# Edge records of a message-passing kernel taken apart for two batches at once, at the end of each pair

**Trace summary.** One profiled execution on the slowest core, in us unless ns is written; L12 is line 12 of the kernel. 1 busy time (PEld: TensorE's weight loads), 2 busy tenths in 40 slices (PEclk: granted clock), 3 DMA queues, 4 the chain that ended last, 5 costly groups with the idle time before them and its releaser, 6 DMA issues.

```text
span 3532.2 us, 86877 instructions
## 1 busy us (share of the span) xinstructions
PE 3032.1 (86%) x18620; PEld 2370.3 (67%) x18620; DVE 3133.7 (89%) x6632; ACT 2889.1 (82%) x10552; POOL 2343.4 (66%) x2242
## 2 busy tenths in 40 slices
PE   4699976777774778999999999999999999999977
PEld 4477743333334767888777877777787787778764
DVE  7699999999983446999999999999999999999978
ACT  5255569999994667999999999999999999999975
POOL 4011137777775777777777777777777777777760
PEclk9988977777777999999999999999999999999998
DMA  3011111111116666666666666666666666666671
GB/s 146 1 49 49 49 39 47 46 47 46 47 48 188 180 180 177 173 177 173 173 170 172 173 173 173 173 173 173 168 172 169 174 171 168 173 172 170 172 134 21
DMA packets 272736, 466.26 MB, mean 132 GB/s; under 512 B 156777, under 2 KB 181821, under 8 KB 272317
## 3 DMA queue, kind: packets, MB, share of 16 engines
q0 software_dynamic: 122496, 419.30, 43.7%
q1 hardware_dynamic: 149949, 44.44, 5.4%
HBM read 414.61 MB, written 48.97 MB: 131 GB/s over the span
## 4 chain that ended last, share of the span: by engine, by line
PE 29%; DVE 25%; issue 24%; DVEq 9%; POOL 8%; DMA 4%; SPq 1%; POOLq 1%; ACT 0%; ACTq 0%
PE psum L1518 6%; DVEq L1172 6%; POOL space L622 5%; DVE space L1237 5%; PE psum L1519 4%; PE psum L1521 3%; DMA space<-node_table,space 3%; PE psum L1555 3%; DVE space L1250 2%; DVE space L1176 2%; POOL edge_table L609 2%; PE psum L1427 2%; DVE space L954 2%; DVE space L1182 2%; DVE space L1222 1%
## 5 line engine op out<-in xcount | busy, mean ns | idle before, releaser
L622 POOL DMA_INDIRECT space<-node_table,space x1712 | 1810.3, 1057 | 575.1 <-issue 470.4
L1518 PE MATMUL psum<-space 128*128 128x192 f32 x3424 | 915.2, 350 | 203.8 <-DVE space L1193 203.4
L855 ACT ACTIVATE space<-psum,space 128x64 f32<-128x64 f32 x3136 | 708.6, 402 | 160.8 <-PE psum L1555 123.2
L1519 PE MATMUL psum<-space 128*128 128x160 f32 x3424 | 756.6, 303 | 0.0
L1518 PEld LDWEIGHTS psum<-space 128*128 128x128 f32 x3424 | 534.0, 195 | 292.8 <-DVE space L1176 194.2
L755 ACT ACTIVATE space<-space 128x160 f32<-128x160 f32 x1712 | 604.2, 455 | 142.0 <-DMA space<-node_table,space 119.0
L1521 PE MATMUL psum<-space 128*128 128x96 f32 x3424 | 620.7, 264 | 0.0
L1519 PEld LDWEIGHTS psum<-space 128*128 128x128 f32 x3424 | 616.1, 194 | 0.0
L1521 PEld LDWEIGHTS psum<-space 128*128 128x128 f32 x3424 | 568.9, 194 | 0.0
L769 ACT ACTIVATE space<-iota,space 128x128 f32<-128x128 f32 x1712 | 553.5, 419 | 0.0
L609 POOL DMA_INDIRECT edge_table<-xall x404 | 437.4, 1083 | 145.3 <-issue 125.3
(11 more groups left out here) (242 smaller groups left out, 5171.1 us busy)
## 6 DMA issues: line engine op xcount, KB each, us to landing
space<-node_table,space POOLq DMA_INDIRECT x1712
node_table<-space SPq DMA_DIRECT2D x48, 224.0 KB
edge_table<-space SPq DMA_DIRECT2D x8, 888.0 KB, 19.7
space<-edge_table SPq DMA_DIRECT2D x428, 16.0 KB
edge_table<-xall POOLq DMA_INDIRECT x404, 2.4
space<-in_x_dram SPq DMA_DIRECT2D x49, 80.0 KB, 1.9
xall<-in_x_dram SPq DMA_DIRECT2D x1, 3840.0 KB
out_dram<-space SPq DMA_DIRECT2D x49, 66.2 KB
```

Source lines behind the costliest of these rows:

```text
L622: g.indirect_dma_start(out=feat[r][:, j, :], out_offset=None, in_=nodes, in_offset=bass.IndirectOffsetOnAxis(ap=col_of[r][:, j:j + 1].bitc ...
L855: last = a.activation(prod_ss[h][:, :, n2 * (BANK // S) + k], psum[:, n % SRING, k * S:(k + 1) * S], ACT.Copy, scale=agg0[p][:, at:at + 1])
L1518: t.matmul(to, hot[r][:, j, :], feat[r][:, j, 0:SUMS], start=(n == 0), stop=False, skip_group_check=True)
L1519: t.matmul(to[:, 0:D], hot[r][:, j, :], feat[r][:, j, DIST_AT:DIST_AT + D], start=False, stop=False, skip_group_check=True)
```

**Old kernel.**

| | before |
|---|---|
| time, median of 3 | 3549.37 us (3548.85 to 3554.71) |
| profiled execution | 3534.0 us, span 3532.2 us |
| PE busy | 3032.1 us (86%) |
| DVE busy | 3133.7 us (89%), 6632 instructions |
| ACT busy | 2889.1 us (82%), 10552 instructions |
| POOL busy | 2343.4 us (66%), 2242 instructions |
| DMA | 466.26 MB, mean 132 GB/s |

**Reference program.**

```python
xj = node_features[col]                       # one gather per edge
s = xj[:, :64]; v = xj[:, 64:].reshape(e, 32, 3)
m0 = s @ Wm_ss * dist * INV8 + jnp.einsum('eui,ei->eu', v, r_vec) @ Wm_vv * (INV_SQRT3 * INV_SQRT32)
m1 = (s @ Wm_sv)[:, :, None] * r_vec[:, None, :] * INV8 + jnp.einsum('eui,uw->ewi', v, Wm_vs) * dist[:, :, None] * INV_SQRT32
m0 = m0 + s @ Lm_s * INV8
m1 = m1 + jnp.einsum('eui,uw->ewi', v, Lm_v) * INV_SQRT32
agg = jax.ops.segment_sum(jnp.concatenate([m0, m1.reshape(e, 96)], axis=-1), row, num_segments=n)
a0 = agg[:, :64]; a1 = agg[:, 64:].reshape(n, 32, 3)
u0 = jnp.einsum('nu,nv,uvw->nw', xs, a0, Wu_ss) * INV64 + jnp.einsum('nui,nvi,uvw->nw', xv, a1, Wu_vv) * (INV_SQRT3 * INV32)
u1 = jnp.einsum('nu,nvi,uvw->nwi', xs, a1, Wu_sv) * INV_SQRT2048 + jnp.einsum('nui,nv,uvw->nwi', xv, a0, Wu_vs) * INV_SQRT2048
u0 = u0 + xs @ Lu_s * INV8; u1 = u1 + jnp.einsum('nui,uw->nwi', xv, Lu_v) * INV_SQRT32
x = _layernorm(x + node_features + concat(u0, u1))
```

**Patch.** The small buffers of the records, attributes, columns and negated rows are carved in pairs, each buffer of before being one half of a pair. `merge` and `negate_rows` take a pair in one instruction of twice the width. VectorE's merge of batches q + 3 and q + 4 stands at the end of odd batch q, and in the update behind its slot; it waits until ScalarE and VectorE have read the attributes of batch q, where the merge of before waited for batch q - 1. ScalarE's negation stands behind every odd batch. `s_merged` and `s_row` count pairs, and the waits of SyncE, GpSimd and ScalarE for them are renumbered.

```diff
--- before.py
+++ after.py
@@ -275,12 +275,16 @@
 
         carve_g = carve_from(space[:, :], 0, SORT_WORDS + REGION - KEPT)
         sums = carve_g([NB, SUMS])
-        raw = [carve_g([LANE * REC]) for _ in range(RING)]
-        parts = [w.bitcast(BF16).rearrange("p (j w) -> p j w", w=PARTS) for w in raw]
-        attr_of = [carve_g([LANE, 4]) for _ in range(RING)]
-        minus_row = [carve_g([LANE]) for _ in range(RING)]
+        raw_two = [carve_g([2 * LANE * REC]) for _ in range(RING // 2)]
+        raw = [raw_two[r // 2][:, r % 2 * LANE * REC:(r % 2 + 1) * LANE * REC] for r in range(RING)]
+        parts_two = [w.bitcast(BF16).rearrange("p (j w) -> p j w", w=PARTS) for w in raw_two]
+        attr_two = [carve_g([2 * LANE, 4]) for _ in range(RING // 2)]
+        attr_of = [attr_two[r // 2][:, r % 2 * LANE:(r % 2 + 1) * LANE, :] for r in range(RING)]
+        minus_two = [carve_g([2 * LANE]) for _ in range(RING // 2)]
+        minus_row = [minus_two[r // 2][:, r % 2 * LANE:(r % 2 + 1) * LANE] for r in range(RING)]
         row_off = [carve_g([LANE, P]) for _ in range(2)]
-        col_of = [carve_g([LANE], I32) for _ in range(RING)]
+        col_two = [carve_g([2 * LANE], I32) for _ in range(RING // 2)]
+        col_of = [col_two[r // 2][:, r % 2 * LANE:(r % 2 + 1) * LANE] for r in range(RING)]
         feat = [carve_g([LANE, NODE]) for _ in range(RING)]
         r_t = [carve_g([LANE, 3 * V]) for _ in range(RING)]
         hot = [carve_g([LANE, P]) for _ in range(RING)]
@@ -491,16 +495,16 @@
             for k in range(SLOTS4):
                 sp.wait_ge(s_scattered[k], 16 * (CHUNKS // SLOTS4))
 
-            def load_record(q, r, first=False):
-                if not first:
-
-                    sp.wait_ge(s_merged, q - RING + 1)
-                    sp.wait_ge(s_row, q - RING + 1)
+            def load_record(q, r, m=None):
+                if m is not None and r % 2 == 0:
+
+                    sp.wait_ge(s_merged, m - RING // 2 + 1)
+                    sp.wait_ge(s_row, m - RING // 2 + 1)
                 sp.dma_start(raw[r].rearrange("p (h f) -> p h f", h=2),
                              batch_records[ds(q, 1)].rearrange("q p h f -> (q p) h f")).then_inc(s_rec[r], 16)
 
             for r in range(RING):
-                load_record(r, r, first=True)
+                load_record(r, r)
             sp.wait_ge(s_turned, 1)
             sp.dma_start(xall[:, 0:NB - 1, :], x[0:(NB - 1) * P, :].rearrange("(b p) d -> p b d", p=P)).then_inc(s_x, 16)
             sp.dma_start(xall[0:NTAIL, NB - 1, :], x[(NB - 1) * P:N, :]).then_inc(s_x, 16)
@@ -525,11 +529,11 @@
 
             with sp.Fori(1, PLAIN // RING) as i:
                 for r in range(RING):
-                    load_record(i * RING + r, r)
+                    load_record(i * RING + r, r, i * 2 + r // 2)
 
             def eight_batches(t, p, store=True, first=False):
                 for s in range(PER_BLOCK):
-                    load_record(PLAIN + t * PER_BLOCK + s, s % RING)
+                    load_record(PLAIN + t * PER_BLOCK + s, s % RING, PLAIN // 2 + t * 4 + s // 2)
                     if store and s == 4:
                         store_block(t - 3, 1 - p, first)
 
@@ -612,8 +616,8 @@
 
             pool.wait_ge(s_node, 16 * NB)
 
-            def gather(q, r, first=False):
-                pool.wait_ge(s_merged, q + 1)
+            def gather(q, r, m, first=False):
+                pool.wait_ge(s_merged, m + 1)
                 if not first:
 
                     pool.wait_ge(s_grp, 2 * q - 2 * RING + 2)
@@ -624,10 +628,10 @@
                         in_offset=bass.IndirectOffsetOnAxis(ap=col_of[r][:, j:j + 1].bitcast(U32), axis=0)).then_inc(s_xg[r], 16)
 
             for r in range(RING):
-                gather(r, r, first=True)
+                gather(r, r, r // 2, first=True)
             with pool.Fori(1, BATCHES // RING) as i:
                 for r in range(RING):
-                    gather(i * RING + r, r)
+                    gather(i * RING + r, r, i * 2 + r // 2)
 
         @block.scalar
         def _(act):
@@ -756,12 +760,13 @@
                                         scale=attr_of[r][:, j, 3:4])
                 last.then_inc(s_xd, 1)
 
-            def negate_rows(q, r, at):
-                act.wait_ge(s_rec[r], at)
-                a.activation(minus_row[r], parts[r][:, :, 0], ACT.Copy, scale=-1.0).then_inc(s_row, 1)
-
-            def take_rows_off(q, r, first=False):
-                act.wait_ge(s_row, q + 1)
+            def negate_rows(h, at):
+                act.wait_ge(s_rec[2 * h], at)
+                act.wait_ge(s_rec[2 * h + 1], at)
+                a.activation(minus_two[h], parts_two[h][:, :, 0], ACT.Copy, scale=-1.0).then_inc(s_row, 1)
+
+            def take_rows_off(q, r, m, first=False):
+                act.wait_ge(s_row, m + 1)
                 if not first:
 
                     act.wait_ge(s_row_hot, q - 1)
@@ -776,23 +781,24 @@
                     act.wait_ge(s_grp, 2 * q - 2 * RING + 2)
                 a.activation(hot[r], row_off[r % 2], ACT.Relu, bias=1.0, scale=-1.0).then_inc(s_row_hot, 1)
 
-            def rows_ahead(q, r, at, first=False, ends=0):
+            def rows_ahead(q, r, m, at, first=False, ends=0):
+
                 if ends < 3:
                     compare_rows(q + 1, (r + 1) % RING, first)
                 if ends < 2:
-                    take_rows_off(q + 2, (r + 2) % RING)
-                if ends < 1:
-                    negate_rows(q + 3, (r + 3) % RING, at)
+                    take_rows_off(q + 2, (r + 2) % RING, m + 1)
+                if ends < 1 and r % 2:
+                    negate_rows(r // 2, at)
 
             def four_batches(i, first=False):
                 for r in range(RING):
                     times_dist(i * RING + r, r, i * 16 * LANE + 16 * LANE)
-                    rows_ahead(i * RING + r, r, i * 16 + (16 if r == 0 else 32), first and r < RING - 1)
-
-            for r in range(3):
-                negate_rows(r, r, 16)
-            take_rows_off(0, 0, first=True)
-            take_rows_off(1, 1, first=True)
+                    rows_ahead(i * RING + r, r, i * 2 + r // 2, i * 16 + 32, first and r < RING - 1)
+
+            for h in range(2):
+                negate_rows(h, 16)
+            take_rows_off(0, 0, 0, first=True)
+            take_rows_off(1, 1, 0, first=True)
             compare_rows(0, 0, first=True)
             four_batches(0, first=True)
             with act.Fori(1, PLAIN // RING // 2) as i:
@@ -893,7 +899,7 @@
                     q = PLAIN + t * PER_BLOCK + s
                     at = PLAIN // RING + t * 2 + s // RING
                     times_dist(q, s % RING, at * 16 * LANE + 16 * LANE)
-                    rows_ahead(q, s % RING, at * 16 + (16 if s % RING == 0 else 32), ends=max(0, s - PER_BLOCK + 4) if ends else 0)
+                    rows_ahead(q, s % RING, PLAIN // 2 + t * 4 + s // 2, at * 16 + 32, ends=max(0, s - PER_BLOCK + 4) if ends else 0)
                     slot(t, p, s, **parts)
 
             a.activation(std, ident[:, 0:1], ACT.Sqrt)
@@ -1157,15 +1163,16 @@
             v.memset(w_lin, 0.0).then_inc(s_w, 1)
 
 
-            def merge(q, r, at, first=False):
-                if not first:
-
-                    dve.wait_ge(s_xd, q - RING + 1)
-                    dve.wait_ge(s_rho, q - RING + 1)
-                dve.wait_ge(s_rec[r], at)
-                v.tensor_reduce(attr_of[r], parts[r][:, :, ATTR_AT:PARTS].rearrange("p j (a n) -> p j a n", n=3), AX_X, ALU.add)
+            def merge(h, at, used=None):
+                if used is not None:
+
+                    dve.wait_ge(s_xd, used)
+                    dve.wait_ge(s_rho, used)
+                dve.wait_ge(s_rec[2 * h], at)
+                dve.wait_ge(s_rec[2 * h + 1], at)
+                v.tensor_reduce(attr_two[h], parts_two[h][:, :, ATTR_AT:PARTS].rearrange("p j (a n) -> p j a n", n=3), AX_X, ALU.add)
                 with nc.allow_low_precision(reason="whole numbers"):
-                    v.tensor_reduce(col_of[r], parts[r][:, :, COL_AT:COL_AT + 2], AX_X, ALU.add).then_inc(s_merged, 1)
+                    v.tensor_reduce(col_two[h], parts_two[h][:, :, COL_AT:COL_AT + 2], AX_X, ALU.add).then_inc(s_merged, 1)
 
             def add_group(q, r, h):
 
@@ -1192,17 +1199,18 @@
                 dve.wait_ge(s_vp, q + 1)
                 v.tensor_reduce(f[:, :, D:D + V], vprod[r].rearrange("p j (u i) -> p j u i", i=3), AX_X, ALU.add).then_inc(s_xr, 1)
 
-            AHEAD = RING - 1
-            for r in range(AHEAD):
-                merge(r, r, 16, first=True)
+            for h in range(2):
+                merge(h, 16)
             for r in range(RING):
                 batch(r, r, 16 * LANE, add=(r > 1), first=True)
-                merge(r + AHEAD, (r + AHEAD) % RING, 16 if r == 0 else 32, first=(r == 0))
+                if r % 2:
+                    merge(r // 2, 32, r + 1)
             with dve.Fori(1, PLAIN // RING) as i:
```

(7 more changed lines are left out.)

**Estimate beforehand.** No engine alone was taken to bound the kernel where the change acts. VectorE's 0.12 us a pair gave 23 us over 192 pairs, half of it counted: 3538 us, range 3512 to 3568 us.

**Outcome.** Change in run time: +0.36%.

The changed kernel took 3561.16 us (median of 21 runs, 3546.32 to 3565.21), the kernel before 3547.35 us (21 runs, 3529.22 to 3555.57). The ratio is 1.0036 with a 95% interval of 1.0025 to 1.0048: 0.36% slower, about 13 us.

A forecast was written before the change was run, and what follows sets the result against it.

The forecast's parts named there:

- What bounds the kernel: Between 1700 and 3400 us: no engine alone; VectorE idle about 61 us, TensorE waiting 73 us, GpSimd about 3 us slack a period.
- The late release: Gather of q + 3 released a slot later in the update: about 1 us late once a period, taken up by GpSimd's slack.
- the wait for ScalarE: New wait of the pair merge: should rarely bite, as ScalarE has read odd batch q some 1.6 us before its slot ends.
- The saving: VectorE's merges in the update: 0.24 us a pair for 0.36 us, 0.12 us saved, 23 us over 192 pairs.
- Half of 23 us: Share of VectorE's gain over 192 pairs counted on in the kernel's time, since TensorE and GpSimd are nearly full too.
- The strongest way to the other side: GpSimd idled by later gathers and waiting for ScalarE: 0.5 us in each of 48 periods beyond the gain, 3573 us; slower 0.26.

**Why the prediction was wrong.**

The prediction was 3538 us, some 11 us faster than before; measured were 3561.16 us, about 13 us slower. The main cause: in the update the gathers of one batch in two are released a slot later, and GpSimd, which issues them, had no slack to take that up. With the release alone moved back ahead of the slot, the loss was gone (3547.83 us beside 3552.97 us of the kernel before in the same group of runs).

**What bounds the kernel: wrong, and the failed step.** The prediction gave no engine the bound alone and GpSimd "about 3 us of slack in a period of 44.5 us". That slack was read in a single period of the kernel before, from two gaps:

```profile
2510.96 1.07 POOL L622 DMA_INDIRECT space<-node_table,space  x1 [1.33 <-PE psum L1521]
2513.98 0.94 POOL L622 DMA_INDIRECT space<-node_table,space  x1 [1.95 <-issue]
```

The period was not a typical one: in 42 periods only seven gaps reached 1 us, and it held two of them. The second gap stands inside a batch, where the program waits for nothing, so it was no time left over for a late release. Over 42 periods GpSimd stood idle for 423.9 us ahead of 1346 gathers, and 0.30 us of it belongs to each gather whether it waits or not; 20 us are left, 0.5 us a period. GpSimd's gathers set the pace of the update, though not by much: with one gather of four left out the kernel took 3412.57 us in place of 3553 us, but in the update's 42 periods only 51 us of 1858.3 us went, and then VectorE was full (busy for 1787.4 of 1807.1 us). So the prediction was right that VectorE is nearly full too; what it had wrong is that GpSimd has room.

**The late release: named, and dismissed.** The prediction said that the gathers of batch q + 3 are released a slot later, and that GpSimd's slack takes this up. This is the main cause of the measured loss. With the change kept but the column indices of the pair added up ahead of the slot, so that the gathers are released there, the kernel took 3547.83 us, 0.9986 of the time of before (0.9973 to 0.9999), where the changed kernel stands at 1.0036. From batch 76 to batch 412 (42 periods) the changed kernel needed 10.9 us more, and 8.7 us of that is time that GpSimd waited ahead of a batch's first gather (4.6 us before, 13.3 us after, 0.6 us with the columns early). That run took the wait for ScalarE off the release too. The place alone was tried the other way round: with the single merges of before, and their old waits, put behind the slot and nothing in pairs, the kernel took 3616.25 us, 63 us more, with 45.9 us more idle time and 22.3 us longer gathers on GpSimd in that stage. That price can't be carried over to each late release: of the waits ahead of first gathers there, all 55.8 us came once in each of the 21 iterations of VectorE's loop, behind the first slot after the loop's end, with 4.4 us of long instructions ahead of the merge. The changed kernel merges behind odd slots only and has none behind that one.

**The saving: right in size on VectorE, over-valued in the end.** A merge of double width was to hold VectorE for 0.24 us, and it did (2503.02 to 2503.26 us). By 0.12 us a pair VectorE was to save 20.2 us over the 168 pairs of those 42 periods; its busy time fell by 10.3 us in the changed kernel and by 17.6 us with the columns ahead of the slot. Half of 23 us was to come out in the time. With the late release mended the pairing is worth about 5 us (0.14%, 0.01% to 0.27%): there GpSimd's first gathers waited for only 0.6 us in the stage, so that more time saved on VectorE could not shorten it.

**The wait for ScalarE: right for this kernel, not in general.** The new wait for the products of the odd batch was to bite rarely. In the full kernels VectorE's unexplained idle time ahead of the first product of a batch was the same in the stage, 13.3 us before and 14.1 us after, 19 times each. With one gather of four left out it was 4.0 us before and 44.2 us after, and the change cost 22.6 us there (3412.57 against 3435.17 us). Writing VectorE's loop out for six periods, so that it has 7 ends in place of 21, took that gap away (3395.82 us for the kernel before, 3390.69 us for the changed one). So that wait matters where it stands just ahead of the end of a loop and GpSimd does not hide it. The traces show how. VectorE's sequencer issued nothing for 3.1 to 3.5 us (medians of the eight traces) behind each taken branch at the end of this loop. In the kernel before with three gathers the branch ran early, and VectorE's queued work covered that gap. In the changed one the sequencer first stood for 1.8 us at the wait, and it resumed 1.94 us (median) after VectorE had run out of work. "Runtime: NRT & Kernel Launch" of the Trainium skill, section "Instruction fetch mechanics", says that a taken branch to a target outside the window of fetched pages stalls until the page is there; the gap of some 3 us behind each taken branch, beside 0.07 us behind the one that leaves the loop in the kernels with three gathers, agrees with it, but no run here shows a fetch of instructions in that gap.

**The strongest way to the other side.** It was the late release together with the wait for ScalarE, at 3573 us, with a chance of 0.26. The first half of it, the late release, came true with about half the size: 10.9 us over 42 periods, 0.26 us a period net of the saving, and not 0.5 us.

**What to carry to other kernels.**

Before an engine is called free, take its fixed gap for each instruction off its idle time, and sum over the whole stage and not over one period; an engine that issues gathers can be full at 77% busy, as GpSimd was here. A gap where the program waits for nothing is no slack either. An instruction that releases such an engine belongs ahead of long work, even where it would be cheaper behind it: split it, give the small part that releases early a semaphore of its own, and let the rest come late. A wait just ahead of the end of a loop is worth more than its own time, because the sequencer can no longer run ahead over the loop's end: here about 2 us of VectorE's time at each end, once GpSimd was relieved.

**What was not expected of the hardware.**

- A gather that waits for nothing takes GpSimd 0.94 to 0.95 us and 0.30 us between two, but the mean is 1066 ns before, 1084 ns with the single merges behind the slot. The median of the line before is 946 ns and its longest gather 2453 ns; what lengthens some of them was not looked into.
- The end of VectorE's loop shows as about 2.2 us of idle time where a wait stands just ahead of it (44.2 us in 20 times), and as 0.3 us in the mean where none does (4.0 us in 13 times), both with one gather of four left out. Behind the taken branch itself the sequencer issues nothing for 3.1 to 3.5 us (medians) in each of the eight traces. Behind the branch of GpSimd's loop, whose body is only 16 gathers and their waits, it was 0.11 us, 86 times in the kernel before. Writing the loop out, 14 ends less, gave 44.5 us in the changed kernel and 16.8 us in the other.
- Between the end of the reduce that releases a gather and that gather's start on a waiting GpSimd it was 0.9 us (2536.86 to 2537.76 us with the single merges behind the slot, 2573.69 to 2574.60 us with three gathers in the changed kernel). So a release that comes when GpSimd is already waiting cost another 0.9 us in these two places.
- The part ahead of the batches, whose instructions are the same in all these kernels, ended, by the start of the first batch's first product, between 1082.6 and 1106.7 us in eight profiled executions. Two single profiles can differ by 24 us for no reason in the code; here the difference to be explained was 13 us. The granted clock of TensorE over that part was 0.83 in the shortest and 0.79 in the longest, while it was 1.00 in the update of both.
